# Adding the routed experts' output at its destination in place of sorting it back

### What is the reference?

```python
def _L3_ffn_ref(hidden_states, router_w, expert_gate, expert_up, expert_down, shared_gate, shared_up, shared_down):
    x = hidden_states.reshape(-1, d)
    logits = jnp.einsum('td,ed->te', x, router_w)
    top_logit = jnp.max(logits, axis=-1)
    top_idx = jnp.argmax(logits, axis=-1)
    score = jax.nn.sigmoid(top_logit)
    onehot = jax.nn.one_hot(top_idx, n_experts, dtype=x.dtype)
    xs = x * score[:, None]
    g = jnp.einsum('td,edf->etf', xs, expert_gate)
    u = jnp.einsum('td,edf->etf', xs, expert_up)
    h = jax.nn.silu(g) * u
    eo = jnp.einsum('etf,efd->etd', h, expert_down)
    moe_out = jnp.einsum('te,etd->td', onehot, eo)
    sh = jax.nn.silu(x @ shared_gate) * (x @ shared_up) @ shared_down
    return (moe_out + sh).reshape(seq, bs, d)
...
x = x + jnp.tanh(g_ffn[3]) * _L3_ffn_ref(_layernorm(x, axis=-1), ...)
```

### What does the change do?

`x` with the shared expert's part in it is stored in `out` right behind the fetches. VectorE multiplies each routed tile with the gate as it takes it out of PSUM. GpSimd waits until `x` is stored and then scatters each tile straight into `out`, with `compute_op=ALU.add`. The read back, the final addition and the final store go, and so does `expert_y`. `out` becomes token by token, with 23 x 128 more rows for the padding, which the host cuts off.

```diff
@@ SyncE
                 sp.dma_start(rows[:, a:b, :], k.sorted_x.rearrange("(r p) d -> p r d", p=P)[:, a:b, :]).then_inc(fetched[g], 16)
+            for q in range(NQ):
+                a, b = q * TQ, (q + 1) * TQ
+                sp.wait_ge(s.x, q + 1)
+                sp.dma_start(k.out[0:NTOK, :].rearrange("(t p) d -> p t d", p=P)[:, a:b, :], k.x[:, a:b, :]).then_inc(k.stored, 16)
             sp.wait_ge(returned, 16 * R3)
-            for q in range(NQ):
-                a, b = q * TQ, (q + 1) * TQ
-                sp.dma_start(back[:, a:b, :], k.expert_y[0:NTOK, :].rearrange("(t p) d -> p t d", p=P)[:, a:b, :]).then_inc(back_done[q], 16)
-            for q in range(NQ):
-                a, b = q * TQ, (q + 1) * TQ
-                sp.wait_ge(k.x_final, q + 1)
-                sp.dma_start(k.out[:, a:b, :], k.x[:, a:b, :]).then_inc(k.stored, 16)
-            sp.wait_ge(k.stored, 16 * NQ)
@@ GpSimd
             pool.wait_ge(row_done, 1)
+            pool.wait_ge(k.stored, 16 * NQ)
             for r in range(R3):
                 pool.wait_ge(y_done, r + 1)
-                nc.gpsimd.indirect_dma_start(k.expert_y, bass.IndirectOffsetOnAxis(y_row[:, r:r + 1], 0), rows[:, r, 0:D], None).then_inc(returned, 16)
+                nc.gpsimd.indirect_dma_start(k.out, bass.IndirectOffsetOnAxis(y_row[:, r:r + 1], 0), rows[:, r, 0:D], None, compute_op=ALU.add).then_inc(returned, 16)
@@ VectorE
-                V.tensor_copy(rows[:, i, 0:D], out_bank[i % 2][:, 0:P]).then_inc(y_done, 1)
+                V.tensor_scalar(rows[:, i, 0:D], out_bank[i % 2][:, 0:P], k.tg[:, 7:8], None, ALU.mult).then_inc(y_done, 1)
...
-            for q in range(NQ):
-                a, b = q * TQ, (q + 1) * TQ
-                dve.wait_ge(s.x, q + 1)
-                dve.wait_ge(back_done[q], 16)
-                V.scalar_tensor_tensor(k.x[:, a:b, :], back[:, a:b, :], k.tg[:, 7:8], k.x[:, a:b, :], ALU.mult, ALU.add).then_inc(k.x_final, 1)
@@ host
-    out = nc.dram_tensor("out_dram", (P, NT, D), mybir.dt.float32, kind="ExternalOutput").ap()
+    out = nc.dram_tensor("out_dram", (NTOK + R3 * P, D), mybir.dt.float32, kind="ExternalOutput").ap()
```

More of the change, by code:

```diff
@@ L125, in setup @@
     k.sorted_x = nc.dram_tensor("sorted_x", (R3 * P, D + 1), f32).ap()
-    k.expert_y = nc.dram_tensor("expert_y", (NTOK + R3 * P, D), f32).ap()
     k.combine = nc.dram_tensor("combine", (E0, NTOK), f32).ap()
@@ L146, in setup @@
     k.stored = k.sem("stored")
-    k.x_final = k.sem("x_final")
     k.pool_ln = k.sem("pool_ln")
@@ L2278, in layer3_ffn @@
     returned = k.sem("returned3")
-    back_done = [k.sem(f"back3_{q}") for q in range(NQ)]
     xT_bank, xT_done, gu_bank, silu_done, h_done, hT_bank, hT_done, y_bank, y_done = (k.sem(n) for n in (
@@ L2288, in layer3_ffn @@
     small = k.arena[:, 6, :]
-    back = k.arena[:, 7, :].rearrange("p (t d) -> p t d", t=NT)
     at = [0]
@@ L2317, in _ @@
                 sp.dma_start(rows[:, a:b, :], k.sorted_x.rearrange("(r p) d -> p r d", p=P)[:, a:b, :]).then_inc(fetched[g], 16)
-            sp.wait_ge(returned, 16 * R3)
             for q in range(NQ):
                 a, b = q * TQ, (q + 1) * TQ
-                sp.dma_start(back[:, a:b, :], k.expert_y[0:NTOK, :].rearrange("(t p) d -> p t d", p=P)[:, a:b, :]).then_inc(back_done[q], 16)
-            for q in range(NQ):
-                a, b = q * TQ, (q + 1) * TQ
-                sp.wait_ge(k.x_final, q + 1)
-                sp.dma_start(k.out[:, a:b, :], k.x[:, a:b, :]).then_inc(k.stored, 16)
-            sp.wait_ge(k.stored, 16 * NQ)
+                sp.wait_ge(s.x, q + 1)
+                sp.dma_start(k.out[0:NTOK, :].rearrange("(t p) d -> p t d", p=P)[:, a:b, :], k.x[:, a:b, :]).then_inc(k.stored, 16)
+            sp.wait_ge(returned, 16 * R3)
         @block.gpsimd
@@ L2631 @@
            for n, v in arrays.items()}
-    out = nc.dram_tensor("out_dram", (P, NT, D), mybir.dt.float32, kind="ExternalOutput").ap()
+    out = nc.dram_tensor("out_dram", (NTOK + R3 * P, D), mybir.dt.float32, kind="ExternalOutput").ap()
     program(nc, ins, out)
     r = run_bass_kernel_spmd(nc, [{n + "_dram": v for n, v in arrays.items()}], core_ids=[0])
-    return r.results[0]["out_dram"].transpose(1, 0, 2).reshape(B, S, D)
+    return r.results[0]["out_dram"][:NTOK].reshape(B, S, D)
```

### What did one profiled run look like?

One profiled execution on the slowest core, in us unless ns is written; L12 is line 12 of the kernel. 1 busy time (PEld: TensorE's weight loads), 2 busy tenths in 40 slices (PEclk: granted clock), 3 DMA queues, 4 the chain that ended last, 5 costly groups with the idle time before them and its releaser, 6 DMA issues. The chain is left out here.

```text
span 826.3 us, 10650 instructions
## 1 busy us (share of the span) xinstructions
PE 632.1 (76%) x3358; PEld 471.3 (57%) x3362; DVE 543.0 (66%) x1431; ACT 375.8 (45%) x682; POOL 333.1 (40%) x380
## 2 busy tenths in 40 slices
PE   6847969999999967899965797588615527379893
PEld 5646648888888854677652355566502315354682
DVE  6475636666666647589848676559889876663353
ACT  4465335555555524365514455535548633332230
POOL 5777026666666660000938001843130060306252
PEclk9866989999999977699976998579756757659897
DMA  9000074454445349000000000300000000001313
GB/s 344 39 2 0 1 133 129 130 126 129 127 129 127 102 167 262 32 1 1 1 1 1 1 1 0 52 1 1 1 1 0 1 0 2 1 0 52 90 36 125
DMA packets 31559, 48.50 MB, mean 59 GB/s; under 512 B 7904, under 2 KB 16224, under 8 KB 30480
## 3 DMA queue, kind: packets, MB, share of 16 engines
q1 hardware_dynamic: 30256, 45.25, 19.8%
q0 software_dynamic: 1248, 2.57, 1.0%
HBM read 42.54 MB, written 5.26 MB: 58 GB/s over the span
## 5 line engine op out<-in xcount | busy, mean ns | idle before, releaser
L506 POOL TENSOR_TENSOR act_lo<-w_dn,act_hi 128x512 fp32r<-128x512 f32 x88 | 114.0, 1296 | 99.6 <-ACT act_hi L572 99.6
L728 DVE TENSOR_TENSOR work<-bank,w_ga 128x512 f32<-128x512 f32 x88 | 60.9, 692 | 75.8 <-PE bank L336 63.0
L572 ACT CAST act_hi<-w_dn 128x512 fp32r<-128x512 f32 x88 | 54.6, 621 | 90.1 <-DVE w_dn L737 90.1
L737 DVE TENSOR_TENSOR w_dn<-bank,work 128x512 f32<-128x512 f32 x88 | 59.8, 681 | 0.0
L241 POOL TENSOR_SCALAR shift<-mv 128x4 f32<-128x4 f32 x24 | 6.9, 289 | 121.2 <-DVE mv L222 119.7
L255 ACT ACTIVATE h<-x,shift,rstd 128x128 f32<-128x128 f32 x72 | 30.3, 484 | 54.0 <-POOL shift L246 54.0
L579 ACT ACTIVATE bank<-bank 128x512 f32<-128x512 f32 x88 | 51.0, 580 | 3.5 <-PE bank L336 2.2
L1520 PE MATMUL bank<-w_p,arena 128*128 128x512 f32 x96 | 46.2, 633 | 2.0 <-ACT arena L1446 1.7
L1059 PEld LDWEIGHTS bank<-arena,work 128*128 128x128 f32 x256 | 32.5, 198 | 20.8 <-ACT work L1036 20.2
L334 PE MATMUL bank<-hT_hi,hi_gate 128*128 128x512 f32 x88 | 36.1, 410 | 6.5 <-DVE w_dn L737 5.8
L1283 PE MATMUL bank<-arena 128*128 128x512 f32 x64 | 36.4, 656 | 2.3 <-DVE arena L1183 1.4
(11 more groups left out here) (440 smaller groups left out, 1775.6 us busy)
## 6 DMA issues: line engine op xcount, KB each, us to landing
w_ga<-combine SPq DMA_DIRECT2D x32, 256.0 KB, 3.3
w_ga<-combine SPq DMA_DIRECT2D x16, 224.0 KB, 3.1
w_ga<-combine SPq DMA_DIRECT2D x16, 192.0 KB, 3.0
w_ga<-combine SPq DMA_DIRECT2D x16, 160.0 KB, 2.8
w_ga<-combine SPq DMA_DIRECT2D x16, 128.0 KB, 3.0
w_ga<-combine SPq DMA_DIRECT2D x16, 96.0 KB, 2.6
w_p<-p_dram SPq DMA_DIRECT2D x1, 1536.0 KB, 8.2
sorted_x<-zero SPq DMA_DIRECT2D x1, 1483.5 KB, 21.7
```

The costliest lines, as they stand in the source:

```text
L506: G.tensor_tensor(act_lo[:, i % 3, :], act3[:, i % 3, :], act_hi[:, i % 3, :], ALU.subtract).then_inc(lo_done, 1)
L572: nc.scalar.copy(act_hi[:, i % 3, :], act3[:, i % 3, :]).then_inc(hi_done, 1)
L728: V.tensor_tensor(prod[:, i % 4, :], ups[i % 3][:, :], wb[:, i % NB, :], ALU.mult).then_inc(prod_done, 1)
L737: V.tensor_tensor(act3[:, i % 3, :], gates[i % 3][:, :], prod[:, i % 4, :], ALU.mult).then_inc(act_done, 1)
```

### What were the times without the change?

| | us |
|---|---|
| time, median of 3 runs | 826.98 |
| lowest and highest | 825.34, 827.66 |
| the profiled execution's own time | 828.29 |
| its span in the trace | 826.3 |
| TensorE busy in it | 632.1 |
| VectorE busy in it | 543.0 |
| ScalarE busy in it | 375.8 |
| GpSimd busy in it | 333.1 |

### Did it help?

The edit hardly moved the run time (-0.27%).

| | before | after |
|---|---|---|
| time, median of 12 runs, us | 827.56 | 824.70 |
| lowest and highest | 825.34, 828.60 | 823.30, 826.99 |
| the profiled execution's own time | 828.29 | 823.30 |
| its span in the trace | 826.3 | 821.2 |

The ratio is 0.9973, with a 95% interval from 0.9962 to 0.9985: 1.2 to 3.1 us faster (2.9 between the medians), where 7.8 were forecast. The profiled execution after is the fastest of its twelve, so the two spans are not to be subtracted. Before the first fetch of the sorted rows nothing was changed, yet its issue lies at 763.55 us in one trace and at 761.65 in the other. From the fetch to the end it is 826.3 - 763.55 = 62.75 us before and 821.2 - 761.65 = 59.55 after: 3.2 us less, close to the 2.9 us between the medians.

What follows compares the result with a forecast made beforehand. The prediction took TensorE to set the routed loop's pace. From 827.0 us it took 8.6 for the tail, added 1.0 for the addition and allowed 0.0 to 0.5 for contention: about 819.4; it predicted 819.2, range 816.5 to 823.0.

Steps and rivals of the forecast that it cites:

- TensorE sets the pace of the routed loop, and the multiply in place of the copy costs nothing: Routed loop: TensorE is busy 9.97 of ten us, GpSimd 5.50; VectorE has slack for a multiply replacing a copy.
- The read back, the last addition and the last store go, worth 8.6 us: Tail: everything from the last scatter's landing at 816.74 to the final store's landing goes, 8.6 us.
- The addition costs 0.5 to 1.5 us, in the landing of the last scatter: Last scatter: each row is read before it is written, adding 0.5 to 1.5 us to a plain scatter's 2.25.
- GpSimd, at 1.26 us a scatter, catches up with a late start long before the loop ends: Routed loop: if the store delays the start by 0.5 us or so, GpSimd at 1.26 us a scatter makes it up.
- a costlier issue as the way to a slower kernel: GpSimd's scatters: issue at twice 0.96 us plus the 0.30 gap gives about 832 us; slower by over 0.3%: chance 0.06.
- The closing follows the last scatter's landing directly, by roughly 1 us: End of the last block: with the old tail gone, roughly 1 us of closing comes directly behind the last scatter.
- The early store of 1 MB lands near 776 us and costs 0 to 0.5 us: Behind the fetches, same queue: x lands near 776, about when the first scatter was due; 0.0 to 0.5 us lost in contention.

### Why the gain was a third of the forecast

The kernel takes 824.7 us where 819.2 were forecast, with 816.5 to 823.0 as the range: the direction was right, and the gain of 2.9 us between the medians is little over a third of the 7.8 forecast. The main cause of the small gain: a scatter that adds at its destination holds GpSimd for 1.56 us in place of 0.96, GpSimd falls behind the loop, and the last scatter starts 4.3 us behind the last tile in place of 1.2. With the addition alone taken out of the scatters, the kernel took 821.4 us, and its last scatter started 1.2 us behind the last tile.

In time since the first fetch's issue, the traces before and after account for it like this:

| us from the fetch | before | after |
|---|---|---|
| last tile ready | 49.70 | 49.51 |
| last scatter starts | 50.94 | 53.84 |
| it has landed, SyncE goes on | 53.2 | 57.2 |
| GpSimd's drain is over | 55.2 | 58.8 |
| end of the span | 62.75 | 59.55 |

- **TensorE sets the pace of the routed loop, and the multiply in place of the copy costs nothing.** Right. The copy out of PSUM took 0.28 us and the multiply takes 0.34; the last tile is ready 49.5 us from the fetch, 49.7 before. TensorE sets the pace of the tiles, but no longer that of the scatters.
- **The read back, the last addition and the last store go, worth 8.6 us.** Right that they go: from the last scatter's start to the end it was 11.8 us and is now 5.7. That is 6.1 us less, where the 8.6 less 1.0 for the addition's landing made 7.6; the missing 1.5 us are in the closing, below.
- **The addition costs 0.5 to 1.5 us, in the landing of the last scatter.** The size of the landing was right: 3.3 us in place of 2.25. But the issue was left at 0.96 us, and the landing no longer sets the end, as GpSimd's drain ends 1.6 us behind it.
- **GpSimd, at 1.26 us a scatter, catches up with a late start long before the loop ends.** This is the step that failed. The 1.26 us is the plain scatter's step; the adding one's is 1.86 us, and the loop delivers a tile every 1.80. GpSimd has no slack at all: it never makes up the 0.9 us with which it starts, loses another 1.3 us in twenty tiles, and the last two tiles come 0.95 and 0.62 us apart and cost it 1.86 each. The last scatter starts 2.9 us later than before for that. In the kernel before, the first scatter was 0.8 us behind its tile and the third only 0.3: the plain ones did make it up. When all but the last scatter were plain writes, it started 1.2 us behind the last tile, and the kernel took 823.0 us. With the adding scatters put under the old tail, the time rose by 4.8 us to 831.4. The prediction did name a costlier issue as the way to a slower kernel, priced at twice the issue time and 832 us; the true cost is 1.6 times, and a step of 1.86 us cost 3 us at the last scatter's start, where one of 2.22 us would have put it over 10 us later, by the estimate of 23 scatters from 776.5 us on.
- **The closing follows the last scatter's landing directly, by roughly 1 us.** This failed too. At the end of the block GpSimd drains, for 3.4 us behind its last scatter, and the others wait for it: SyncE had the landing 57.2 us from the fetch and could go on at 58.9. Before, the same drain was over 6.6 us before SyncE passed its last wait. That is about 1.5 us of the missing gain. That figure is read from the trace: with the drain left out of the block, the drain of the barrier behind it took 3.24 us instead, started later, and the kernel took 826.9 us, so no kernel without the drain was measured.
- **The early store of 1 MB lands near 776 us and costs 0 to 0.5 us.** It had landed by about 771.5 us in the trace after, 9.9 us from the fetch where 776 would be 12.5, and 2 us before the first tile was ready, and the first scatter started 0.86 us behind that tile, where it was 0.83 without the store and the wait. Without the store the kernel took 825.1 us, and with the store held until the fetches were through 825.1; its cost is not resolved, but it is not the main cause.

The terms together: 2.9 us for the late last scatter and 1.5 us for the drain are 4.4 us of the 5.5 by which the time is over the forecast. About 0.6 us of the rest is that the kernel before itself had 827.56 us as its median in the later and larger set of runs, against 826.98. The sum itself comes to 819.4 with nothing lost to the store and to 819.9 with 0.5 lost; the forecast lies 0.2 under it with no reason given. The last 0.3 us are the difference between the two traces, 3.2 us apart, and the medians, 2.9 us apart.

The Trainium skill, in "DMA: Bandwidth & Descriptors", section "SWDGE vs HWDGE vs iDMA", says that for a DMA issued from GpSimd a core of GpSimd computes the descriptors in software, and that accumulation during a transfer goes by this path alone. The traces agree that the addition is paid for on GpSimd: its own instruction grew by 0.6 us, from the first scatter on, when nothing was queued ahead of it. What GpSimd does in that time no run shows.

### What carries over to other kernels?

Price a DMA that adds at its destination as work of the engine that issues it, not as latency only: compare the step of its issues with the rate at which the loop delivers, and with the burst at the loop's end, where tiles come faster than in the middle. In this loop, where GpSimd's step was longer than the loop's, a late start was carried to the end. Before a tail is cut, look in the closing rows of the block for what is hidden under it: here GpSimd's drain behind its scatters becomes the last thing that ends.

### What did the runs show of the hardware?

- An adding scatter of 128 rows of 512 bytes takes GpSimd 1.56 us to issue, a plain one 0.96. It goes out as 144 packets in place of 32: the software queue has 1248 packets for 39 plain scatters in the kernel before, 3824 for 16 plain and 23 adding ones after (16 x 32 + 23 x 144), and 1360 with one adding one, with 2.57 MB each time. It lands 3.3 us (the median) behind its issue in place of 2.25, and in the loop the DMA engines are busy for 0.42 of the time in place of 0.12.
- GpSimd's first drain behind indirect DMAs took 3.2 to 3.4 us from its last scatter's end, plain or adding ones, and 3.24 us in the kernel where it started only after all of them had landed. In the six blocks without indirect DMAs the row of GpSimd's drain ends 0.07 us behind its last operation, and the barriers' drains took 41 to 100 ns.
